# Third layer's passes of a graph-network kernel: each batch's incidence in two transfers instead of one

## The chip, the cores and the metric

The kernel is one program on one core of a Trainium2 chip. The metric is device time of one launch in microseconds (us); lower is better.

## What is computed

Four message-passing layers run over one graph of 6,250 nodes and 200,000 edges (sorted by target), 64 features a node. Each layer normalises the nodes, runs its own network and adds the result to `x`:

```python
h = jnp.maximum(_layernorm(x, axis=-1), 0.0)
x = x + _L2_gnn_ref(h, edge_index, edge_weight, ...)      # the third layer
...
def gcn_conv(x, W, b, src, dst, ew, num_nodes):           # called twice in it
    deg = jax.ops.segment_sum(ew, dst, num_segments=num_nodes) + 1.0
    dinv = jax.lax.rsqrt(deg)
    norm = dinv[src] * ew * dinv[dst]
    h = x @ W
    agg = jax.ops.segment_sum(norm[:, None] * h[src], dst, num_segments=num_nodes)
    return agg + h * (1.0 / deg)[:, None] + b
```

The change is in the segment sum of `gcn_conv`, so it runs twice: once in each of the third layer's two convolutions. The fourth layer has two sums of the same kind, in code that the change does not touch.

## The kernel before

**The product.** The sum over edges is a product of the node table (6,272 x 64, held in SBUF as 49 node tiles of 128 rows, `buf.table`) and a weighted incidence matrix that the first layer has written to HBM (`dr["inc2"]`, f32). Edges are taken in tiles of 128, and a tile's targets lie in a window of 3 to 8 nodes, so an edge tile needs only `win` columns of the matrix, for each of 49 node tiles. In the kernel's words: a **unit** is 6 edge tiles, laid out in HBM as 49 node tiles by 6 x `win` columns; a **batch** is 24 edge tiles (4 units, windows of 3, 4 or 5) or 12 edge tiles (2 units, windows of 6, 7 or 8). TensorE adds up the 49 node tiles of a batch into one PSUM bank (`m.ps[2 + n.h]`, L1843; even node tiles into the upper half of the partitions, odd ones into the lower), 98 matmul instructions in the trace, since an f32 product is issued as two. VectorE then adds the bank's windows into the node array `m.E` (L1883), one window after the other, at places that it loads from a table.

**The pass.** One call of `weighted_sums` is a **pass** of 70 batches. The first 56 alternate: an even batch of 24 tiles comes from the front steps, an odd one of 12 tiles from the rear steps. Four of them are one turn `i` of a loop (`weighted_slots`), i = 0 to 13. The last 14 batches (`TailBatch`) have 12 tiles each. I name four stages of a pass: **A** is i = 0 to 6 (28 batches: windows of 3 in front, 6 behind, 1764 KB a batch), **B** is i = 7 to 11 (20 batches: 1764 to 2940 KB), **C** is i = 12 and 13 (8 batches: 2940 and 2352 KB in turn) and **D** the last 14 (2352 KB each).

**The late groups.** A quarter of the edges, the late part, is not in the stored matrix: 98 groups of 512 edges. GpSimd gathers their source rows by four indirect DMAs a group (L578) into six slots in turn. VectorE and ScalarE build one-hot columns (L1868, L1814, L1817), TensorE multiplies (L1850) into bank 4 or 5, and VectorE adds the window (L1892). The batches of a turn carry 2, 1, 2 and 1 groups, a tail batch one.

**The buffers.** `buf.inc` has two halves, h = 0 for even batches and 1 for odd ones. All incidence transfers are issued from SP's queue (L1796). The order is kept by rings, semaphores on which one engine counts up what it has finished (`Ring.inc`) and another waits (`Ring.done`): `used` counts batches whose 49 node tiles TensorE has read, so SP waits for batch n - 2 before it issues batch n into the same half; `landed[h]` counts a half's transfers; `summed` counts batches that VectorE has added, and TensorE waits for batch n - 2 there before it writes the bank again; `seg` and `late_added` do the same for the groups.

`SPLIT` is 25. The fourth layer's `stored_sums` brings its incidence (bf16) in two pieces too, node tiles 0 to 24 and 25 to 48, issued at L2282.

Of the kernel before, what the change touches and what calls it, by code (L numbers as in the profile page):

```python
# [24 lines left out]
P = 128  # L25
N = 6250
E = 200000
D = 64
DE = 32
NT = -(-N // P)  # L30
# [25 lines left out]
UNIT_TILES = 2 * PER_GROUP  # L56
# [32 lines left out]
WEIGHTED_BATCH = max(s.cols for s in STEPS) * NT  # L89
# [39 lines left out]
SPLIT = NT // 2 + 1  # L129
# [13 lines left out]
def ds(start, size):  # L143
    return bass.ds(start, size)


def bc(ap, shape):
    return ap.to_broadcast(shape)
# [440 lines left out]
def first_ids(nc, m, act, idx_set, first=0, slots=U):  # L589
    for u in range(slots):  # L590
        nc.scalar.copy(m.idx[:, u, :], m.src[:, (first + u) * J:(first + u + 1) * J]).then_inc(idx_set, 1)
# [1144 lines left out]
def weighted_slots(eng, body):  # L1736

    def batch(n):  # L1740
        if n < 0:
            return None
        if n >= 4 * PAIRS + TAIL:
            return None
        if n >= 4 * PAIRS:
            return TailBatch(n - 4 * PAIRS)
        i, k = n // 4, n % 4
        return WeightedBatch(i, k, rear_step(i) if k % 2 else front_step(i))

    for first, last, front, rear in segments():  # L1750
        for k in range(4):
            n = 4 * first + k
            body(batch(n), batch(n - 1), batch(n - 2))
        if last > first + 1:
            with eng.Fori(first + 1, last) as i:
                at = lambda k: WeightedBatch(i if k >= 0 else i - 1, k % 4, (front, rear)[k % 2])
                for k in range(4):
                    body(at(k), at(k - 1), at(k - 2))
    for n in range(4 * PAIRS, 4 * PAIRS + TAIL + 1):
        body(batch(n), batch(n - 1), batch(n - 2))  # L1760
# [5 lines left out]
def weighted_sums(nc, m, dr, name):  # L1766

    buf = WeightedBuffers(m)
    st = Stage(nc, name)
    gathered = st.keep(m.gathered)
    idx_set, turns, ids_set, chain, weights_set = (
        st.sem(n) for n in ("ids_set", "gather_turns", "id_row_set", "tile_added", "weights_set"))  # L1780
    landed = [st.sem(f"incidence_in{h}") for h in range(2)]
    plain, oh, seg, used, late_added, summed = (Ring(st, n) for n in (
        "plain_onehot", "onehot", "segments", "incidence_used", "late_added", "batch_summed"))
    ids = m.ps[6][:, 0:WIN]

    def incidence(n):
        return buf.inc[:, n.h, 0:n.size]

    with nc.Block() as block:
        @block.sync  # L1790
        def _(sp):
            def share(n, old, older):
                if not n:
                    return
                used.done(sp, n.b, 2)
                sp.dma_start(incidence(n), dr["inc2"][:, ds(n.at, n.size)]).then_inc(landed[n.h], 16)  # L1796

            weighted_slots(sp, share)

        @block.gpsimd  # L1800
        def _(pool):
            gather_program(nc, m, pool, buf.rows, dr["tab2"], idx_set, seg, gathered, turns, NG - WEIGHTED_LATE, SLOTS)

        @block.scalar
        def _(act):
            oh.start(act)
            first_ids(nc, m, act, idx_set, WEIGHTED_LATE, SLOTS)

            def share(n, old, older):
                if not n:  # L1810
                    return
                for g in n.groups:
                    plain.done(act, g.q)
                    nc.scalar.copy(m.near[:, g.b, 0:J], m.ew[:, g.tiles()]).then_inc(weights_set, 1)  # L1814
                    act.wait_ge(weights_set, g.q + 1)
                    for j in range(J):
                        last = nc.scalar.activation(m.onehot[:, g.b, j, :], m.hi1[:, g.b, j, :], ACT.Copy,  # L1817
                                                    scale=m.near[:, g.b, j:j + 1])
                    oh.inc(last)
                for g in n.groups:  # L1820
                    if g.has_next():
                        g.gathered(act, gathered)
                        nc.scalar.copy(m.idx[:, g.u, :], m.src[:, g.tiles(SLOTS * J)]).then_inc(idx_set, 1)

            weighted_slots(act, share)

        @block.tensor
        def _(pe):
            for r in (seg, used):
                r.start(pe)  # L1830

            def share(n, old, older):
                if not n:
                    return
                units = n.tiles // UNIT_TILES
                inc = incidence(n).rearrange("p (a t c) -> p a t c", a=units, t=NT)
                pe.wait_ge(landed[n.h], n.b * 8 + (16 - 8 * n.h))
                if older:
                    summed.done(pe, older.b)
                for t in range(NT):  # L1840
                    half = slice(0, D) if t % 2 == 0 else slice(D, P)
                    out = m.ps[2 + n.h][half, 0:n.cols].rearrange("p (a c) -> p a c", a=units)
                    last = nc.tensor.matmul(out, buf.table[:, t, :], inc[:, :, t, :], start=(t < 2), stop=(t >= NT - 2))  # L1843
                used.inc(last)
                for g in n.groups:
                    oh.done(pe, g.q)
                    late_added.done(pe, g.q, 2)
                    g.gathered(pe, gathered)
                    for j in range(J):
                        last = nc.tensor.matmul(m.ps[4 + g.b][0:D, 0:WIN], buf.rows[:, g.u * J + j, :],  # L1850
                                                m.onehot[:, g.b, j, :], start=(j == 0), stop=(j == J - 1))
                    seg.inc(last)

            weighted_slots(pe, share)

        @block.vector
        def _(v):
            for r in (plain, late_added, summed):
                r.start(v)
            nc.vector.tensor_copy(ids, m.iota[:, 0:WIN]).then_inc(ids_set, 1)  # L1860
            v.wait_ge(ids_set, 1)

            def share(n, old, older):
                if n:
                    for g in n.groups:
                        oh.done(v, g.q, 2)
                        seg.done(v, g.q, 2)
                        plain.inc(nc.vector.tensor_tensor(  # L1868
                            m.hi1[:, g.b], bc(ids.unsqueeze(1), [P, J, WIN]),
                            bc(buf.late[:, ds(g.q, 1), :].rearrange("p a j -> p (a j)").unsqueeze(2), [P, J, WIN]),  # L1870
                            ALU.is_equal))
                if not old:
                    return
                win, last = old.win, old.tiles - 1
                summed.done(v, old.b, 1)
                places = window_bases(nc, v, m.tile_i, old.tile(0), 12)
                v.sem_clear(chain)
                used.done(v, old.b)
                for k in range(last + 1):
                    if k and k % 12 == 0:  # L1880
                        places = window_bases(nc, v, m.tile_i, old.tile(k), 12)
                    at = ds(places[k % 12], win)
                    add = nc.vector.tensor_tensor(m.E[:, at], m.E[:, at], m.ps[2 + old.h][:, k * win:(k + 1) * win], ALU.add)  # L1883
                    add.then_inc(chain, 1)
                    if k:
                        add.wait_op(chain, k, "sem-ge")
                bases = window_bases(nc, v, m.base_i, old.groups[0].q + WEIGHTED_LATE, len(old.groups))
                v.wait_ge(chain, last + 1)
                for g, base in zip(old.groups, bases):
                    seg.done(v, g.q)  # L1890
                    late_added.done(v, g.q, 1)
                    late_added.inc(nc.vector.tensor_tensor(m.E[0:D, ds(base, WIN)], m.E[0:D, ds(base, WIN)],  # L1892
                                                           m.ps[4 + g.b][0:D, 0:WIN], ALU.add))
                late_added.done(v, old.groups[-1].q)
                v.sem_inc(summed.s, 1)

            weighted_slots(v, share)
            summed.done(v, WEIGHTED_BATCHES - 1)

    st.close()  # L1900
# [791 lines left out]
```

## Time and profile before

| what | value |
|---|---|
| three runs | 6716.19, 6719.29, 6729.53 us; median 6719.29 |
| the profiled execution's own time | 6720.69 us |
| its span | 6718.9 us |
| TensorE matmuls busy | 5202.3 us (77%) |
| VectorE busy | 4366.8 us (65%) |
| GpSimd busy | 4367.0 us (65%) |
| the two third-layer passes in the trace | 4504.1 to 5058.4 and 5178.0 to 5735.6 us, first to last batch |
| incidence matmuls (L1843) in them | 683.8 us busy, 110.4 us idle before them |

The span is the trace's first to last instruction; what lies around it is 1.8 us. The engines work at once, so shares do not add up. A wait is the idle time of an engine just before an instruction, put down to the event that ended it. "GB/s" is what all DMA queues moved in a stretch, "DMA" or "DMA share" how busy the core's 16 DMA engines were on average. "PEclk" is the granted TensorE clock as a share of full speed; a single stretch is at 0.50 (1.2 GHz) or 1.00 (2.4 GHz).

### The profile page before, as it was taken

The numbers are of one execution on the slowest core, as the hardware profiler recorded it, in microseconds if no ns is written. First come the engines' busy times: TensorE is split into PE (matmuls) and PEld (weight loads), VectorE is DVE, ScalarE is ACT, GpSimd is POOL, SyncE is SP. The second block draws the span as 40 slices with busy tenths as digits, with TensorE's granted clock in tenths as the row PEclk, the third lists the DMA queues.
The fourth block names the chain that finished last, engine by engine and source line by source line (L and its number), as shares of the span: only waits on it lengthen the run. The fifth ranks groups of instructions, "written<-read, shape, count | busy, mean of one in ns | idle before, by whom it ended". The sixth has DMA issues, their size and how long they took to land. (4 is left out here: it accounts for less than half of the span.)

```text
span 6718.9 us, 171421 instructions
## 1 busy us (share of the span) xinstructions
PE 5202.3 (77%) x50340; PEld 4007.4 (60%) x50340; DVE 4366.8 (65%) x14512; ACT 2158.6 (32%) x7206; POOL 4367.0 (65%) x4479
## 2 busy tenths in 40 slices
PE   5788899978788688888888888866764677388686
PEld 3677777755555355655556666546763677277475
DVE  7888888888899556666666665445434543555555
ACT  2333444444454133334445553232211221100100
POOL 0677777777777077777777777727752775077374
PEclk9999999677788599999999998878886888699798
DMA  2555555666666234344444554337882788288585
GB/s 69 150 152 154 160 168 173 184 196 199 208 226 222 66 104 107 107 107 119 119 128 142 157 159 112 76 105 264 308 325 98 270 302 319 85 317 284 179 302 158
DMA packets 491056, 1189.12 MB, mean 177 GB/s; under 512 B 224848, under 2 KB 259022, under 8 KB 461780
## 3 DMA queue, kind: packets, MB, share of 16 engines
q1 hardware_dynamic: 282778, 678.93, 29.3%
q0 software_dynamic: 167936, 262.17, 17.0%
q10 hardware_dynamic: 40032, 244.07, 9.3%
q8 instruction: 172, 2.82, 0.2%
q14 instruction: 138, 1.13, 0.0%
HBM read 916.33 MB, written 265.18 MB: 176 GB/s over the span
## 5 line engine op out<-in xcount | busy, mean ns | idle before, releaser
L578 POOL DMA_INDIRECT node_arrays<-tab,gather_ids x3920 | 3814.6, 973 | 1426.1 <-issue 1139.6
L1000 PE MATMUL bank<-node_arrays 128*128 128x147 bf16 (+5 forms) x3528 | 705.0, 376 | 257.6 <-ACT node_arrays L952 253.0
L1843 PE MATMUL bank<-node_arrays 128*64 128x72 f32 (+3 forms) x13720 | 683.8, 267 | 110.4 <-DMA node_arrays<-inc 110.4
L1531 PEld LDWEIGHTS bank<-identity,node_arrays 128*80 128x80 f32 x3136 | 391.1, 162 | 582.1 <-DMA node_arrays<-tab,gather_ids 503.0
L1843 PEld LDWEIGHTS bank<-node_arrays 128*64 128x64 f32 x13720 | 659.8, 160 | 117.0 <-DMA node_arrays<-inc 113.4
L1556 DVE TENSOR_SCALAR node_arrays<-node_arrays,window_node_ids 64x512 f32<-64x512 int32 x392 | 202.6, 517 | 777.2 <-PE bank L1531 422.7
L1013 PE MATMUL bank<-onehot,node_arrays 128*128 128x64 f32 x3136 | 663.0, 381 | 45.5 <-ACT onehot L966 40.8
L1531 PE MATMUL bank<-identity,node_arrays 128*80 128x128 f32 x3136 | 465.4, 296 | 267.9 <-DMA node_arrays<-tab,gather_ids 266.9
L1000 PEld LDWEIGHTS bank<-node_arrays 128*128 128x128 bf16 x3528 | 411.0, 132 | 435.3 <-ACT node_arrays L952 248.3
L1013 PEld LDWEIGHTS bank<-onehot,node_arrays 128*128 128x128 f32 x3136 | 596.5, 284 | 92.8 <-ACT onehot L966 59.0
L1036 DVE SCALAR_TENSOR_TENSOR node_arrays<-bank,near_tile_columns 128x384 bf16<-128x384 f32 x1176 | 648.4, 602 | 3.4
L578 POOL DMA_INDIRECT edge_weights<-tab,gather_ids x512 | 483.1, 943 | 257.2 <-issue 142.9
L1883 DVE TENSOR_TENSOR node_arrays<-node_arrays,bank 128x3 f32 (+4 forms) x2352 | 376.3, 160 | 347.8 <-PE bank L1843 120.8
L1453 ACT CAST node_arrays<-bank 128x343 bf16<-128x343 f32 (+2 forms) x896 | 452.8, 540 | 17.4 <-PE bank L1494 14.9
L1517 PE MATMUL bank<-w_w_m,node_arrays 96*128 96x64 f32 x3136 | 455.4, 291 | 3.7 <-ACT node_arrays L1475 0.7
L966 ACT ACTIVATE onehot<-node_arrays,gates 128x64 f32<-128x64 bf16 x1568 | 417.4, 343 | 120.6 <-ACT node_arrays L952 114.3
L1528 PE MATMUL bank<-node_arrays 96*80 96x512 f32 x784 | 424.5, 624 | 35.3 <-DMA node_arrays<-in_ea_T 35.1
L971 ACT ACTIVATE gates<-gate_inputs,w_cb 128x4 f32<-128x4 f32 x392 | 116.6, 297 | 1005.9 <-DVE gate_inputs L1076 992.1
L2316 PE MATMUL bank<-node_arrays 128*128 128x224 bf16 (+2 forms) x3332 | 350.8, 267 | 108.6 <-DVE node_arrays L2382 67.5
L1517 PEld LDWEIGHTS bank<-w_w_m,node_arrays 96*128 96x128 f32 x3136 | 400.5, 200 | 35.6 <-ACT node_arrays L1475 9.6
L2382 DVE TENSOR_TENSOR node_arrays<-node_arrays,bank 128x7 f32 (+2 forms) x1792 | 293.1, 164 | 165.9 <-issue 51.8
L2316 PEld LDWEIGHTS bank<-node_arrays 128*128 128x128 bf16 x3332 | 300.1, 102 | 153.4 <-DVE node_arrays L2382 54.1
(274 smaller groups left out, 8109.1 us busy)
## 6 DMA issues: line engine op xcount, KB each, us to landing
node_arrays<-inc SPq DMA_DIRECT2D x52, 2352.0 KB
node_arrays<-inc SPq DMA_DIRECT2D x60, 1764.0 KB
node_arrays<-in_dst_rows SPq DMA_DIRECT2D x784, 128.0 KB
node_arrays<-tab,gather_ids POOLq DMA_INDIRECT x3936
inc<-node_arrays ACTq DMA_DIRECT2D x36, 1176.0 KB
node_arrays<-inc SPq DMA_DIRECT2D x28, 1400.0 KB
node_arrays<-inc SPq DMA_DIRECT2D x28, 1344.0 KB
node_arrays<-inc SPq DMA_DIRECT2D x12, 2940.0 KB
```

Of the source, the lines that this page charges most:

```text
L578: nc.gpsimd.indirect_dma_start(rows[:, u * J + j, :], None, table, bass.IndirectOffsetOnAxis(ap=m.idx[:, u, j:j + 1], axis=0)).then_inc(ga ...
L966: last = nc.scalar.activation(m.onehot[:, g.b, j, :], oh1[:, g.b, j, :], ACT.Copy, scale=m.kgate[:, g.b, j:j + 1])
L1000: last = nc.tensor.matmul(build_banks[j][:, 0:g.stretch.width], scaled[g.b][:, j, k, :], mark[:, g.b, j, 0:g.stretch.width], start=(k == 0 ...
L1013: last = nc.tensor.matmul(m.ps[2 + g.b][:, 0:WIN], rows[:, g.u * J + j, 0:2 * D], m.onehot[:, g.b, j, :], start=(j == 0), stop=(j == J - 1))
L1036: nc.vector.scalar_tensor_tensor(out=scaled[g.b][:, j], in0=bc(ids.unsqueeze(1), [P, 3, P]), scalar=lo[:, j:j + 1], in1=bc(near_w[:, g.hal ...
L1453: kept.inc(nc.scalar.copy(unit(g, g.half, g.u * s.per_group + j), build_banks[j % 2][:, 0:s.width].rearrange("p (t c) -> p t c", c=s.win)))
L1517: last = nc.tensor.matmul(m.ps[2 + g.b][:, j * D:(j + 1) * D], m1[:, g.b, j * P:(j + 1) * P], w["w_m2"][:], start=True, stop=True)
L1528: nc.tensor.matmul(z, left[:, g.b, :], right[:, g.b, :], start=True, stop=False)
L1531: last = nc.tensor.matmul(z[:, j * P:(j + 1) * P], rows[:, g.u * J + j, :], m.ident[:], start=False, stop=(j == J - 1))
L1843: last = nc.tensor.matmul(out, buf.table[:, t, :], inc[:, :, t, :], start=(t < 2), stop=(t >= NT - 2))
L1883: add = nc.vector.tensor_tensor(m.E[:, at], m.E[:, at], m.ps[2 + old.h][:, k * win:(k + 1) * win], ALU.add)
L2316: last = nc.tensor.matmul(out, buf.table[:, t, 0:2 * D], inc[part][:, :, k, :], start=(t == 0), stop=(t == NT - 1), skip_group_check=True)
```

## The change

A batch's incidence comes by two transfers, node tiles 0 to 24 and 25 to 48. Each has its own place in the buffer half, its own landing semaphore and its own release: TensorE waits for the first piece, does its 25 node tiles, counts `used` up, waits for the second, does 24 and counts again. SP waits for each piece of batch n - 2 by itself. In HBM a piece is no longer one run a partition, since a unit's 49 node tiles are cut: it is 4 or 2 runs a partition.

```diff
-    landed = [st.sem(f"incidence_in{h}") for h in range(2)]
+    landed = [[st.sem(f"incidence_in{h}{part}") for part in range(2)] for h in range(2)]
+    pieces = (slice(0, SPLIT), slice(SPLIT, NT))
+    piece_at = (0, SPLIT * (WEIGHTED_BATCH // NT))
...
-    def incidence(n):
-        return buf.inc[:, n.h, 0:n.size]
+    def incidence(n, part):
+        units, cols = n.tiles // UNIT_TILES, UNIT_TILES * n.win
+        size = units * cols * len(range(NT)[pieces[part]])
+        return buf.inc[:, n.h, piece_at[part]:piece_at[part] + size].rearrange("p (a t c) -> p a t c", a=units, c=cols)
...
-                used.done(sp, n.b, 2)
-                sp.dma_start(incidence(n), dr["inc2"][:, ds(n.at, n.size)]).then_inc(landed[n.h], 16)
+                source = dr["inc2"][:, ds(n.at, n.size)].rearrange("p (a t c) -> p a t c", a=n.tiles // UNIT_TILES, t=NT)
+                for part, at in enumerate(pieces):
+                    used.done(sp, 2 * n.b + part, 4)
+                    sp.dma_start(incidence(n, part), source[:, :, at, :]).then_inc(landed[n.h][part], 16)
...
-                inc = incidence(n).rearrange("p (a t c) -> p a t c", a=units, t=NT)
-                pe.wait_ge(landed[n.h], n.b * 8 + (16 - 8 * n.h))
-                if older:
-                    summed.done(pe, older.b)
-                for t in range(NT):
-                    half = slice(0, D) if t % 2 == 0 else slice(D, P)
-                    out = m.ps[2 + n.h][half, 0:n.cols].rearrange("p (a c) -> p a c", a=units)
-                    last = nc.tensor.matmul(out, buf.table[:, t, :], inc[:, :, t, :], start=(t < 2), stop=(t >= NT - 2))
-                used.inc(last)
+                for part, at in enumerate(pieces):
+                    inc = incidence(n, part)
+                    pe.wait_ge(landed[n.h][part], n.b * 8 + (16 - 8 * n.h))
+                    if older and part == 0:
+                        summed.done(pe, older.b)
+                    for k, t in enumerate(range(NT)[at]):
+                        half = slice(0, D) if t % 2 == 0 else slice(D, P)
+                        out = m.ps[2 + n.h][half, 0:n.cols].rearrange("p (a c) -> p a c", a=units)
+                        last = nc.tensor.matmul(out, buf.table[:, t, :], inc[:, :, k, :], start=(t < 2), stop=(t >= NT - 2))
+                    used.inc(last)
...
-                used.done(v, old.b)
+                used.done(v, 2 * old.b + 1)
```

TensorE's rows at the end of a pass, before: two of stage D's batches, the first row of each with its waits. A semaphore is printed under the name of the first owner of its number: `setup_h_turned` and `setup_ln_h` are here `landed[0]` and `landed[1]`, `setup_rows_in` is `summed`.

```order
L1843 MATMUL bank<-node_arrays 64x96 [waits setup_rows_in,setup_h_turned]
L1843 MATMUL bank<-node_arrays 64x96 x48
L1850 MATMUL bank<-onehot,node_arrays 64x64 [waits gathered2,setup_zero_out,setup_ln_var]
L1850 MATMUL bank<-onehot,node_arrays 64x64 x3
L1843 MATMUL bank<-node_arrays 64x96 [waits setup_rows_in,setup_ln_h]
L1843 MATMUL bank<-node_arrays 64x96 x48
```

The same place in the changed kernel. `setup_h_turned` and `setup_ln_h` are now the two pieces of half 0, `setup_ln_std` and `setup_ln_var` those of half 1, and `setup_back` is `summed`.

```order
L1850 MATMUL bank<-node_arrays 64x96 [waits setup_back,setup_h_turned]
L1850 MATMUL bank<-node_arrays 64x96 x24
L1850 MATMUL bank<-node_arrays 64x96 [waits setup_ln_h]
L1850 MATMUL bank<-node_arrays 64x96 x23
L1857 MATMUL bank<-onehot,node_arrays 64x64 [waits gathered0,setup_dve,setup_x_in]
L1857 MATMUL bank<-onehot,node_arrays 64x64 x3
L1850 MATMUL bank<-node_arrays 64x96 [waits setup_back,setup_ln_std]
```

The 49 products stand where they stood, in the same order. A second wait, for the landing of the second piece, now stands ahead of the 26th.

SP's rows at the turn from stage C to stage D, before (elements a partition):

```order
L1796 DMA node_arrays<-inc 128x5880
L1796 DMA node_arrays<-inc 128x4704
L1755 REGISTER_ALU
L1755 COMPARE_AND_BRANCH
L1796 DMA node_arrays<-inc 128x4704 x14
```

And in the changed kernel, from the last transfers of the loop to the first three batches of stage D (partitions x runs x elements of a run):

```order
L1802 DMA node_arrays<-inc 128x2x1200
L1802 DMA node_arrays<-inc 128x2x1152
L1755 REGISTER_ALU
L1755 COMPARE_AND_BRANCH
L1802 DMA node_arrays<-inc 128x2x1200
L1802 DMA node_arrays<-inc 128x2x1152
L1802 DMA node_arrays<-inc 128x2x1200
L1802 DMA node_arrays<-inc 128x2x1152
L1802 DMA node_arrays<-inc 128x2x1200
L1802 DMA node_arrays<-inc 128x2x1152
```

Each transfer has become two, in the order of the batches and with nothing else between them.

## Rows read from the trace of the kernel before

**Rows 1.** The page's costliest groups: line, operation, count, busy us, mean ns, idle before.
```profile
L1843 PE MATMUL bank<-node_arrays 128*64 128x72 f32 (+3 forms) x13720 | 683.8, 267 | 110.4 <-DMA node_arrays<-inc 110.4
```

**Rows 2.** Windows: stages A, B, C, D of both passes; busy (instructions), clock, DMA share, GB/s.
```profile
4504.09:4714.06 209.97, 136.84 (x3080) 133.84 (x3081) 103.79 (x574) 57.66 (x247) 158.78 (x169) 0.85 0.73 268
4714.06:4876.85 162.79, 116.11 (x2205) 113.52 (x2203) 76.98 (x423) 40.41 (x182) 123.09 (x131) 0.84 0.84 316
4876.85:4948.24 71.39, 51.71 (x880) 50.47 (x880) 30.11 (x168) 14.95 (x70) 48.29 (x52) 0.86 0.85 327
4948.24:5058.36 110.12, 80.24 (x1479) 78.72 (x1480) 35.75 (x194) 17.40 (x75) 34.75 (x37) 0.85 0.79 288
5178.03:5386.60 208.57, 138.53 (x3079) 135.20 (x3079) 103.53 (x574) 56.25 (x242) 157.69 (x168) 0.84 0.75 275
5386.60:5552.43 165.83, 117.80 (x2205) 115.51 (x2204) 77.79 (x427) 42.96 (x190) 125.31 (x134) 0.83 0.81 307
5552.43:5623.29 70.86, 53.38 (x880) 52.10 (x880) 29.57 (x163) 14.01 (x67) 47.60 (x51) 0.83 0.84 323
5623.29:5735.60 112.31, 81.68 (x1479) 80.41 (x1480) 35.95 (x195) 17.79 (x77) 34.91 (x37) 0.83 0.78 285
```

**Rows 3.** Waits in stage A of the first pass: us in total, times, longest.
```profile
PE bank L1850 <- DMA node_arrays<-tab,gather_ids: 58.5, 16, 6.9
POOL node_arrays L578 <- issue: 49.4, 162, 0.3
```

**Rows 4.** Timeline of TensorE in stage A, the same place of two turns.
```profile
4602.53 0.98 PE L1850 MATMUL bank<-onehot,node_arrays 128*64 128x64 f32 x7 [6.60 <-DMA node_arrays<-tab,gather_ids]
...
4632.54 0.98 PE L1850 MATMUL bank<-onehot,node_arrays 128*64 128x64 f32 x7 [6.44 <-DMA node_arrays<-tab,gather_ids]
```

**Rows 5.** Waits in stage D of the first pass.
```profile
PE bank L1843 <- DMA node_arrays<-inc: 31.2, 11, 4.5
```

**Rows 6.** Timeline of TensorE in stage D: start, length, idle before and what ended it.
```profile
4995.62 5.99 PE L1843 MATMUL bank<-node_arrays 128*64 128x96 f32 x98 [3.65 <-DMA node_arrays<-inc]
...
5003.29 4.34 PE L1843 MATMUL bank<-node_arrays 128*64 128x96 f32 x98 [1.22 <-DMA node_arrays<-inc]
...
5020.34 5.62 PE L1843 MATMUL bank<-node_arrays 128*64 128x96 f32 x98 [4.44 <-DMA node_arrays<-inc]
...
5051.12 7.24 PE L1843 MATMUL bank<-node_arrays 128*64 128x96 f32 x98 [3.15 <-DMA node_arrays<-inc]
```

**Rows 7.** Timeline of SP in stage D: two issues into the same buffer half.
```profile
4986.95 0.33 SPq L1796 DMA_DIRECT2D node_arrays<-inc  x1
...
5001.64 0.33 SPq L1796 DMA_DIRECT2D node_arrays<-inc  x1
```

**Rows 8.** Timelines of TensorE and VectorE in stage C, one pair of batches.
```profile
4920.73 1.03 PE L1850 MATMUL bank<-onehot,node_arrays 128*64 128x64 f32 x15
...
4928.98 0.65 PE L1850 MATMUL bank<-onehot,node_arrays 128*64 128x64 f32 x8 [3.04 <-issue]
...
4922.59 2.30 DVE L1883 TENSOR_TENSOR node_arrays<-node_arrays,bank 128x5 f32 x12 [0.70 <-issue]
...
4929.09 0.21 DVE L1892 TENSOR_TENSOR node_arrays<-node_arrays,bank 64x64 f32 x1 [0.21 <-DVE node_arrays L1892]
```

**Rows 9.** Windows at the start of the fourth layer's first pass, columns as in rows 2.
```profile
5880.00:5910.00 30.00, 25.80 (x367) 24.65 (x368) 9.86 (x55) 0.77 (x4) 20.75 (x22) 0.83 1.00 375
5910.00:5940.00 30.00, 24.55 (x338) 22.98 (x336) 16.32 (x92) 1.16 (x6) 22.64 (x24) 1.00 1.01 368
```

**Rows 10.** L2282, SP's issues in the fourth layer: ns min/median/max.
```profile
L2282 SPq DMA_DIRECT2D node_arrays<-inc x136: 340/373/594, 5879.5 to 6630.9; - x136
```

**Rows 11.** L1843 alone in two windows of stage D: PE, PEld, clock, DMA, GB/s.
```profile
5051.12:5057.15 6.03, 6.03 (x76) 6.03 (x78) 0.50 0.01 3
4987.22:4991.51 4.29, 4.29 (x98) 4.10 (x98) 1.00 0.90 306
```

**Rows 12.** The page's DMA issues: count, KB each, us from issue to landing.
```profile
tab<-node_arrays SPq DMA_DIRECT2D x3, 800.0 KB, 4.3
```

## The prediction

> **What bounds the passes now.** The change touches only the third layer's two passes, 554 and 558 us of the 6720.69 us profiled. The page's costliest groups come first: the incidence matmuls are 683.8 us busy and have 110.4 us of idle time before them, all put down to the incidence transfer [rows 1]. So at most some 110 us of visible wait hangs on that transfer. The windows by stage say where. A turn of the loop has six late groups, 24 gathers. In stage A of the second pass GpSimd does 168 of them in 208.57 us, 1.24 us each [rows 2], and in stage A of the first its longest wait is 0.3 us, the gap between any two of its gathers: it never stops [rows 3]. TensorE stands at the same place of two turns at 4602.53 and 4632.54 us, 30.0 us apart, both times released by a gather [rows 4]. Seven turns at 30.0 make 210.0 us, and the stage takes 209.97. Stage A is GpSimd's.
>
> By the same 30.0 us a turn, stage B (5 turns) would take 150 us and takes 162.79 and 165.83; stage C (2 turns) 60 and takes 71.39 and 70.86; stage D has 14 groups, 56 gathers, 70 us, and takes 110.12 and 112.31 [rows 2]. So something else sets the pace from B on. In D it is plain: TensorE waits 11 times for the incidence in the first pass, 31.2 us [rows 5], and nearly every batch begins on a landing [rows 6].
>
> The DMA engines are not full there either: 0.78 and 0.79 of their time, 285 and 288 GB/s, against 0.85 and 327 GB/s at most in any stage [rows 2]. The cause is a loop. SP issues an even batch at 4986.95, its matmuls start at 4995.62 (8.67 us later), run 5.99 us, and only then, at 5001.64, is the next transfer into this half issued [rows 6, 7]. That is 14.66 us around the loop, while the bytes of two batches (2 x 2.41 MB) would take 13.8 us at 350 GB/s. While TensorE reads a half, that half takes nothing in.
>
> **What the change removes.** In D a piece is 1.2 MB, 3.4 us at 350 GB/s. TensorE can start when the first piece is there, about 3.4 us sooner: 8.67 - 3.4 = 5.3 us after the issue; 25 of 49 node tiles take 2.2 to 3.1 us (4.34 to 5.99 a batch, rows 6). A piece's loop is then about 8 us, and four pieces' bytes are 13.8 us. The loop no longer sets the pace, the bytes do.
>
> The rate is the unknown. From below it is 327 GB/s, the best stage of this layer [rows 2]. From above it is 375 and 368 GB/s, what the fourth layer's halved transfers (runs of 2.7 to 2.8 KB) move when the share is 1.00 [rows 9]. Stage D's runs will be 4.6 to 4.8 KB, C's 2.9 to 4.8 KB, so the row of the fourth layer is near in size. I take 350, the middle: full queues, but with gathers and waits for VectorE between.
>
> *Stages C and D.* Bytes moved: 71.39 x 327 + 110.12 x 288 = 55.1 MB in the first pass, 70.86 x 323 + 112.31 x 285 = 54.9 MB in the second [rows 2]. At 350 GB/s that is 157.3 and 156.9 us. After the last landing there is half a batch of matmuls, 3.5 us (half of the last one's 7.24, rows 6), and a group, 0.6 us [rows 8]: 161.4 and 161.0 us. Before: 181.5 and 183.2. **Gain 20 + 22 us.** Bounds: at 327 GB/s 9 + 11, at 375 GB/s 31 + 33.
>
> *Stage B.* The floor is GpSimd's 150 us. The bytes do not bind: 162.79 x 316 = 51.4 MB, 147 us at 350. But VectorE stands in the loop. After a front batch's matmuls (its groups at 4920.73) VectorE adds 24 windows and two groups, the last at 4929.09. TensorE's group of the odd batch stands idle until 4928.98, 8.25 us on; I read that as a wait for VectorE's first group add, which frees its bank [rows 8]. Then 0.65 us of group and the next front batch's matmuls, 4.4 to 6.9 us: 13.3 to 15.8 us a pair, 26.6 to 31.6 a turn. Three bounds lie at 29 to 31 us, so I take 31 a turn, 155 us. **Gain 8 + 11 us**, between 0 and 13 + 16. In C the same chain (two turns, 63 us at the long end) stays below its bytes.
>
> *Stage A.* **0**: what the split saves is hidden under GpSimd's gathers, which nothing here touches. If that cover were gone, A's transfers would decide: 28 batches of 1.81 MB are 145 us at 350 GB/s, under 210, so half pieces or whole make no difference there.
>
> **What it adds.** 140 more issues on SP's queue, 0.33 to 0.37 us each [rows 7, 10]; SP has nothing else in a pass and waits for TensorE most of it, so 0. If they were on the path, 140 x 0.37 would be 52 us. TensorE gets 140 more waits and semaphore counts, no matmul; where the second piece has landed they cost next to nothing. Where it has not, the late groups of the batch stand behind the waiting matmul, and GpSimd's slots behind them; but before, all 49 node tiles stood behind that same last byte. VectorE waits for the second count, the same moment as before. The shorter runs are priced by rows 9. I take 0 for these together.
>
> **The sum.** 20 + 22 + 8 + 11 = 61 us off 6720.69 gives 6660 us. That execution lies 1.4 us above the median of the runs, so the same for the median within the rounding: **6660**. The bounds together: 20 us off (6700) and 92 off (6629).
>
> On the size of a transfer the Trainium skill (DMA: Bandwidth & Descriptors, sections on the anatomy of one DMA and on bandwidth) speaks against the change: about 2.0 us are fixed in each DMA whatever its size, and one should batch to at least 1 MiB; stage A's pieces, 864 and 900 KB, fall below that. This case's nearest row, an 800 KB store in 4.3 us [rows 12], fits it, being 2.1 us longer than its bytes at 375 GB/s. By the page's figures a whole D batch is 2.0 + 5.5 us and two pieces one after the other 2.0 + 2.8 each, 9.6 us, if nothing overlaps; the sum above takes all of it as overlapped.
>
> **The rivals.**
> *1. Only D gains.* The chain over VectorE, or the gathers, takes the place of the wait in B and C. D alone: 110.12 x 288 = 31.7 MB and 32.0 MB, 90.6 and 91.5 us at 350 GB/s, plus 4.1: 15 + 17 us, **6689**. For it: rows 8, three bounds within 2 us. Against: C's bytes at 327 GB/s are themselves a bound that eases. 0.16.
> *2. The transfer is no faster.* If 0.79 to 0.85 of share is all this mix of gathers and long reads gives, TensorE waits for the same bytes. Only the last half batch of each pass is saved, 2 x 3.5 us: **6714**. Against: rows 9. 0.06.
> *3. The other side: the clock.* TensorE now works in bursts of 2 to 3 us with gaps between. At the granted 0.50 a D matmul takes 79 ns (76 in 6.03 us), at 1.00 44 ns [rows 11]. Were the clock low throughout, a batch would be 98 x 79 = 7.7 us and a group at 1.0 [rows 8], 8.7 against (110.12 - 7.2) / 13 = 7.9 now: 12 us a pass in D. In C the 120 columns of a front batch, by the ratio, make 9.7 us, a pair 9.7 + 7.7 + 2.0 = 19.4 against 17.8, 6 us a pass: **6757**. It decides once a batch costs TensorE more than 7.9 us. Against: after an idle 1.22 us the matmuls ran 4.34 us, full speed, and 5.62 and more only after 3.15 us or longer [rows 6]; the forecast leaves under 2 us idle a batch, in two parts. 0.05.
> *4. A fixed cost that does not overlap.* If the 2.1 us around a transfer [rows 12] fell between two pieces, the 22 more transfers of C and D would cost 46 us a pass, **6813**. Against: rows 9, share 1.00 with halved transfers. It is the page's rule taken as a mechanism of this kernel. 0.03.
>
> **Chances.** The forecast 0.70; its own range is 6630 to 6690. I leave out rivals 2 to 4 on the high side, which with a little of rival 1 makes under 0.2, and range from 6632 to 6700. A change under 0.2% (13 us) is about what a measurement of this kernel can't tell from none. Faster by more: 0.86 (forecast, rival 1). Within: 0.06 (rival 2). Slower: 0.08 (rivals 3, 4).
>
> **What would show it.** Stage A at 208 to 211 us in both passes; D down to 92 to 98 us at a DMA share above 0.9 and 320 GB/s or more; SP's issues in pairs, each following half a batch of matmuls; in D most idle times of TensorE under 2 us, and most batches at the full clock; B between 150 and 160. I am wrong if D's share stays at 0.79 (rival 2), if the granted clock over D falls to 0.6 (rival 3), if equal gaps of 2 us stand between landings (rival 4), or if B and C stay as they are while TensorE's waits move to VectorE or the gathers (rival 1).

## The result: 6656.7 us, and the profile after

Three runs of the changed kernel took 6652.77, 6656.7 and 6665.93 us, median **6656.7** against 6719.29 before: the ratio is 0.9909, with an interval of 0.9891 to 0.9927. Run again beside the kernel before it, it gave 0.9889 (0.9865 to 0.9913). Both put it about 1% faster, by 61 and 75 us; the forecast was 6660.

The page's group of the incidence matmuls, answering to [rows 1]: the idle time before them that the incidence ends is down from 110.4 to 72.0 us, and the matmuls themselves are 31 us shorter, with as many of them.

```profile
L1850 PE MATMUL bank<-node_arrays 128*64 128x72 f32 (+3 forms) x13720 | 653.1, 260 | 72.3 <-DMA node_arrays<-inc 72.0
```

The windows by stage of the changed kernel, A to D of the first pass and A to D of the second, columns as in [rows 2]:

```profile
4517.85:4729.49 211.64, 142.52 (x3079) 139.60 (x3081) 103.74 (x574) 57.64 (x247) 160.14 (x170) 0.82 0.82 272
4729.49:4878.70 149.21, 111.56 (x2204) 110.07 (x2203) 76.52 (x420) 40.49 (x176) 112.65 (x121) 0.86 0.96 336
4878.70:4939.83 61.13, 47.49 (x885) 46.51 (x884) 30.38 (x168) 16.77 (x72) 46.20 (x50) 0.94 1.03 382
4939.83:5034.39 94.56, 69.58 (x1482) 65.40 (x1480) 36.44 (x196) 18.80 (x78) 47.84 (x51) 1.00 0.96 349
5152.85:5364.53 211.68, 142.26 (x3079) 139.76 (x3079) 103.81 (x574) 56.70 (x242) 160.15 (x170) 0.81 0.82 272
5364.53:5514.51 149.98, 109.53 (x2205) 107.77 (x2204) 76.61 (x421) 41.82 (x182) 113.40 (x121) 0.87 0.96 338
5514.51:5574.24 59.73, 47.41 (x885) 46.42 (x884) 30.31 (x167) 16.49 (x71) 45.10 (x49) 0.94 1.02 379
5574.24:5670.30 96.06, 70.92 (x1482) 66.70 (x1480) 36.43 (x196) 18.70 (x78) 48.41 (x52) 0.98 0.95 346
```

Read row by row against [rows 2]: A is 2 to 3 us longer, B 14 and 16 us shorter, C 10 and 11, D 16 and 16. B and C now stand at 29.8 to 30.6 us a turn, the pace of GpSimd's gathers. In A the clock fell from 0.85 and 0.84 to 0.82 and 0.81 and its matmuls are busy 4 to 6 us longer. D of the first pass has gone from a DMA share of 0.79 and 288 GB/s to 0.96 and 349, and its TensorE clock from 0.85 to 1.00.

The timeline of TensorE in D of the changed kernel shows how, answering to [rows 6]. A batch is now 50 and 48 matmul instructions at full speed, in this stretch each with a wait of 0.7 to 0.8 us before it. Before, three of the four batches shown had waits of 3 to 4.5 us and then ran slow:

```profile
4952.18 2.36 PE L1850 MATMUL bank<-node_arrays 128*64 128x96 f32 x50 [0.84 <-DMA node_arrays<-inc]
4955.33 2.20 PE L1850 MATMUL bank<-node_arrays 128*64 128x96 f32 x48 [0.79 <-DMA node_arrays<-inc]
4957.37 0.63 PE L1857 MATMUL bank<-onehot,node_arrays 128*64 128x64 f32 x8
4958.72 2.36 PE L1850 MATMUL bank<-node_arrays 128*64 128x96 f32 x50 [0.72 <-DMA node_arrays<-inc]
4961.88 2.20 PE L1850 MATMUL bank<-node_arrays 128*64 128x96 f32 x48 [0.80 <-DMA node_arrays<-inc]
```

And SP's queue in the same stretch, answering to [rows 7]. The two pieces of one batch's half go out 3.0 us apart, the first 0.03 us after the 50th matmul instruction and not after the 98th:

```profile
4954.57 0.37 SPq L1802 DMA_DIRECT2D node_arrays<-inc  x1
...
4957.57 0.37 SPq L1802 DMA_DIRECT2D node_arrays<-inc  x1
```

The waits of D's first pass, answering to [rows 5]: 25 waits instead of 11, but shorter ones, 1.0 us on average.

```profile
PE bank L1850 <- DMA node_arrays<-inc: 25.0, 25, 2.9
```

**Where the rest of the difference lies.** The two passes together are 78 us shorter in this profile (554.3 + 557.6 to 516.5 + 517.4), but the span only 64. What stands ahead of the first pass, code that the change does not touch, took 13.8 us more in this execution (first incidence matmul at 4517.85 instead of 4504.09 us). The first experiment asks whether that belongs to the change.

### The profile page after: what moved, and what is told of

Read it like the earlier page. It is cut to its first block and busy times, and to the rows that moved or that the text cites. A ratio compares the mean times of both kernels' runs of the same rounds, so it can differ in the third digit from the quotient of the medians.

```text
span 6654.9 us, 171789 instructions
## 1 busy us (share of the span) xinstructions
PE 5181.3 (78%) x50340; PEld 3988.0 (60%) x50340; DVE 4366.6 (66%) x14512; ACT 2165.6 (33%) x7206; POOL 4375.1 (66%) x4479
## 5 line engine op out<-in xcount | busy, mean ns | idle before, releaser
L1850 PE MATMUL bank<-node_arrays 128*64 128x72 f32 (+3 forms) x13720 | 653.1, 260 | 72.3 <-DMA node_arrays<-inc 72.0
L1850 PEld LDWEIGHTS bank<-node_arrays 128*64 128x64 f32 x13720 | 624.0, 155 | 81.6 <-DMA node_arrays<-inc 81.3
```

What stands on the lines that cost most here:

```text
L1850: last = nc.tensor.matmul(out, buf.table[:, t, :], inc[:, :, k, :], start=(t < 2), stop=(t >= NT - 2))
```

## Experiments

The table has every profile's stages, of the first and second pass in us, where "start" is the first incidence matmul; the ratio is to the kernel before, timed beside it, with its interval. C and D are given together, since what C leaves in the queue shortens D.

| kernel | start | A | B | C + D | pass | ratio |
|---|---|---|---|---|---|---|
| before | 4504.1 | 210.0, 208.6 | 162.8, 165.8 | 181.5, 183.2 | 554.3, 557.6 | 1 |
| changed | 4517.9 | 211.6, 211.7 | 149.2, 150.0 | 155.7, 155.8 | 516.5, 517.4 | 0.9909 (0.9891 to 0.9927) |
| changed, again | 4504.4 | 212.3, 212.1 | 150.3, 149.2 | 153.7, 154.8 | 516.3, 516.1 | 0.9889 (0.9865 to 0.9913) |
| release late | 4508.2 | 211.3, 211.1 | 151.0, 150.9 | 158.7, 161.3 | 521.1, 523.3 | 0.9907 (0.9879 to 0.9935) |
| start late | 4518.8 | 209.1, 208.7 | 152.2, 154.9 | 168.5, 163.8 | 529.9, 527.4 | 0.9940 (0.9922 to 0.9959) |
| both late | 4504.2 | 208.2, 208.9 | 167.6, 159.8 | 190.6, 188.5 | 566.4, 557.2 | 1.0029 (1.0011 to 1.0046) |
| three pieces | 4505.8 | 212.8, 212.1 | 150.2, 150.8 | 156.2, 157.1 | 519.2, 519.9 | 0.9894 (0.9876 to 0.9912) |
| groups between | 4498.0 | 232.9, 233.8 | 169.8, 170.4 | 157.8, 157.7 | 560.4, 561.8 | 1.0022 (1.0007 to 1.0036) |
| two gathers | 4530.9 | 203.6, 203.4 | 153.6, 152.3 | 148.7, 149.0 | 505.9, 504.6 | 0.9863 (0.9840 to 0.9886) |
| groups spread | 4503.4 | 195.1, 195.9 | 154.3, 155.2 | 159.7, 160.4 | 509.1, 511.5 | 0.9890 (0.9871 to 0.9909) |
| groups first | 4497.9 | 212.4, 213.1 | 155.2, 155.6 | 158.0, 158.1 | 525.6, 526.8 | 0.9923 (0.9894 to 0.9951) |
| two gathers, first | 4522.8 | 205.9, 206.0 | 157.8, 155.5 | 151.9, 152.6 | 515.6, 514.1 | 0.9876 (0.9847 to 0.9904) |
| spread, first | 4503.0 | 198.8, 197.8 | 157.9, 158.5 | 163.8, 162.5 | 520.4, 518.8 | 0.9896 (0.9873 to 0.9919) |
| two gathers, half the windows | 4517.7 | 145.1, 145.4 | 125.0, 125.1 | 143.1, 143.0 | 413.2, 413.5 | 0.9602 (0.9558 to 0.9646) |

### The changed kernel once more

No edit.

> The changed kernel once more, unaltered. Its profile showed both third-layer passes together 78 us shorter (516.5 and 517.5 us against 554.3 and 557.6) and the layers ahead of the first pass 13.8 us longer (4517.85 against 4504.09 us to the first incidence matmul); its median was 63 us below the one before. Theory 1: the time ahead of the passes varies by execution, since no code there changed; then this execution's first pass starts anywhere between 4500 and 4520 us, the passes take 515 to 519 us again, and the ratio to the kernel before comes out near 0.989. Rival: the change itself lengthens what stands ahead of it (placement of code or semaphores); then the first pass starts at 4515 us or later again and the ratio stays at 0.991.

The first pass starts at 4504.4 us this time and the passes take 516.3 and 516.1 us: theory 1. The same kernel has started at 4517.9 and at 4504.4 us, so the 13.8 us are no part of the change. Over all fourteen profiles, whose code ahead of the passes computes the same, the start lies anywhere from 4498 to 4531 us. The three kernels with half of the gathers are among the late ones (4518 to 4531 us); with one profile each, that can't be told from chance. So single profiles are to be compared by their passes. The four passes of the changed kernel agree within 1.3 us, those of "both late" differ by 9. Swings ahead of the passes go into every ratio, whose interval is 32 us wide here.

### Early start and early release, one at a time

*Release late*: both pieces are counted as read behind the last matmul.

```diff
-                    used.inc(last)
+                last.then_inc(used.s, 2)
```

> Two transfers and two landings as in the changed kernel, but TensorE counts both pieces as read only after the 49th node tile. So the early start stays and the early release is undone. Theory 1 (the loop through a buffer half is only just too long, either cut brings it under the bytes): a half's loop in the last stage is 5.3 us from issue to the first piece, 3.4 us to the second and 2.2 us of matmuls after it, 11 us against 13.8 us of bytes for two batches, so the last stage still takes 95 to 99 us and the whole stays within 15 us of the changed kernel. Rival (the early release is what fills the queue): at least half of the gain goes, 6690 us or more, and the last stage takes 103 us or more at a DMA share near 0.85.

*Start late*: both landings are awaited ahead of the first matmul.

```diff
+                for part in range(2):
+                    pe.wait_ge(landed[n.h][part], n.b * 8 + (16 - 8 * n.h))
                 for part, at in enumerate(pieces):
                     inc = incidence(n, part)
-                    pe.wait_ge(landed[n.h][part], n.b * 8 + (16 - 8 * n.h))
```

> Two transfers and the early release, but TensorE waits for both landings before the first matmul of a batch. The early start is undone. Theory 1: the first piece's loop is 8.7 us to the second landing plus 2.2 to 3 us for 25 node tiles, 11 to 12 us against 13.8 us of bytes: the last stage takes 95 to 101 us, the whole is within 20 us of the changed kernel. Rival (only both together do it): the last stage takes 103 us or more and half of the gain goes.

*Both late*: both of these edits.

> Two transfers of shorter runs and 140 more issues, but one wait for both landings ahead of a batch and one release behind it, so nothing of the early start or early release is left: the price of the split alone. Theory 1: the passes fall back to what they took before (554 and 558 us), plus 0 to 6 us each for the shorter runs, so 6715 to 6735 us. Rival (the gain comes from having more transfers in the queue, not from when halves start and come free): the passes stay below 535 us and the whole below 6690 us.

D of the first pass in the three kernels, in this order, by windows (release late, start late, both late):

```profile
4933.72:5029.25 95.53, 69.63 (x1482) 65.39 (x1480) 36.47 (x196) 18.25 (x78) 45.03 (x48) 1.00 0.97 348
```

```profile
4946.49:5048.70 102.21, 73.98 (x1483) 72.60 (x1483) 36.42 (x196) 18.25 (x78) 41.27 (x44) 0.91 0.90 314
```

```profile
4954.46:5070.58 116.12, 82.67 (x1479) 81.58 (x1480) 36.01 (x195) 17.95 (x77) 34.96 (x38) 0.82 0.80 278
```

The share falls from 0.97 over 0.90 to 0.80. Release late keeps D at 95.5 us in the first pass and gives back 12 us over both passes (1044.4 against 1032.4 in the run beside it): the early start alone is enough to keep the queue fed in D, as theory 1 had it. Start late misses theory 1's size: D is 102.2 and 97.1 us, the passes give back 25 us, and by the ratio 0.5% of the 1.1% is gone: the median is 40 us above the changed kernel run again, where at most 20 was expected. Of the rival's two signs one is there (about half of the gain in the whole is gone) and one is not (D stays below 103 us). By the passes, either half of the change alone brings more than half of their gain (68 and 55 of the 80 us between the kernel before and the changed one run again), so the rival that asked for both together falls. The early start looks like the more valuable one, by 13 us of passes in one profile each; the two ratios' intervals overlap.

Both late is the split without its use. The passes are 12 us longer than before in sum, all of it in the first, where 0 to 6 was expected of each; the ratio is 0.3% on the slow side (1.0011 to 1.0046, 7 to 31 us). That is the whole price of 140 more issues and shorter runs in this arrangement, and the gain is not one of having more transfers.

### A finer cut

```diff
-    pieces = (slice(0, SPLIT), slice(SPLIT, NT))
+    pieces = (slice(0, 17), slice(17, 33), slice(33, NT))
...
-                    used.done(sp, 2 * n.b + part, 4)
+                    used.done(sp, 3 * n.b + part, 6)
...
```

> A batch's incidence in three transfers (17, 16 and 16 node tiles), each landing and released on its own; runs shorter by a third. Theory 1 (after the change stages A to C run at GpSimd's gathers and the last stage at the bytes, share 0.96): nothing is left for a finer cut; A 209 to 213, B 149 to 152, C 59 to 63, D 93 to 98 us in both passes, the whole within 10 us of the changed kernel. Rival (the last stage still loses time at the loop through a buffer half): D falls to 90 us or less.

Every stage is as theory 1 had it, D at 96.2 and 96.3 us. A third piece brings nothing: what holds D now are its bytes.

### The late groups between the pieces

```diff
                     used.inc(last)
-                for g in n.groups:
-                    oh.done(pe, g.q)
...
+                    for g in (n.groups if part == 0 else []):
+                        oh.done(pe, g.q)
...
```

> The changed kernel with a batch's late groups multiplied between its two pieces instead of behind them, as the fourth layer does. Theory 1: in D the groups (0.6 us) fill part of the wait for the second piece, but the bytes set the stage, so D stays at 93 to 97 us; in A to C a wait for a gather now holds back the second piece's release, with the queue not full there, so 0 to 5 us longer. The whole within 10 us of the changed kernel. Rival (TensorE's order still costs in D): D 91 us or less.

This is a clear miss. Stage A is 233 us, its first turn 40 us and the others about 32 instead of 30, and the whole gain is gone. D alone is 88.3 and 88.8 us, the rival's sign, but C is 8 to 9 us longer, and C and D together are 157.8 and 157.7 us, 2 us longer than in the changed kernel's first profile. The queue's state was not the point in A and B; TensorE's order was. As I read it, a wait for the groups in the middle also holds back the second half of the product, and with it VectorE's windows, behind which the next groups' banks come free. The waits in A of this kernel (us, times, longest) fit that: TensorE waits ahead of the groups for no transfer, and ScalarE for VectorE. GpSimd keeps its pace; it works through 187 gathers in A, 19 more than A's own 168, so it runs ahead of TensorE:

```profile
ACT near_columns L1820 <- DVE onehot_src L1875: 104.2, 17, 8.3
...
PE bank L1857 <- issue: 44.1, 12, 5.1
DVE node_arrays L1890 <- PE bank L1850: 30.0, 16, 2.4
POOL node_arrays L578 <- issue: 29.9, 97, 0.7
```

### Is stage A GpSimd's?

*Two gathers*: a group gathers two of its four tiles (`each` is 2 in the third layer's passes), and TensorE multiplies these two twice.

```diff
-        for j in range(J):
+        for j in range(each):
...
-        eng.wait_ge(sems[self.u], self.i * (16 * J) + 16 * J)
+        eng.wait_ge(sems[self.u], self.i * (16 * 2) + 16 * 2)
...
-                        last = nc.tensor.matmul(m.ps[4 + g.b][0:D, 0:WIN], buf.rows[:, g.u * J + j, :],
+                        last = nc.tensor.matmul(m.ps[4 + g.b][0:D, 0:WIN], buf.rows[:, g.u * J + j % 2, :],
```

> The changed kernel with two instead of four gathers a late group in the third layer: the two left out are not replaced, TensorE multiplies the first two tiles' rows twice, so half of the late groups' source rows are wrong and the output with them; TensorE's and VectorE's work is the same. Theory 1 (stages A to C are paced by GpSimd at 30.0 us a turn): a turn now needs 15 us of GpSimd, so A to C fall to the next bound, the bytes or VectorE's chain: A 145 to 175 us instead of 212, B 138 to 150, C 58 to 66; D, which the bytes set, stays at 92 to 96. Both passes together at least 80 us shorter. Rival (TensorE or VectorE, not GpSimd, pace stage A): A stays above 200 us.

GpSimd's work in A is halved and A falls from 212 us only to 203.6. The rival holds: the gathers are one bound of A, and another stands 4% below it. The windows of A and B:

```profile
4530.92:4734.55 203.63, 138.38 (x3080) 135.51 (x3081) 103.42 (x573) 52.73 (x242) 85.73 (x91) 0.84 0.80 276
4734.55:4888.12 153.57, 113.59 (x2203) 112.13 (x2203) 76.65 (x421) 39.21 (x180) 56.57 (x60) 0.84 0.85 312
```

TensorE's timeline there, two successive pairs of batches: the same place of the pair at 4645.40 and 4660.62, 15.2 us apart, with 4.6 us of idle time that no DMA ends.

```profile
4645.40 0.98 PE L1857 MATMUL bank<-onehot,node_arrays 128*64 128x64 f32 x7 [4.63 <-issue]
...
4660.62 0.98 PE L1857 MATMUL bank<-onehot,node_arrays 128*64 128x64 f32 x7 [4.64 <-issue]
```

VectorE's timeline of the same pair has 36 window adds (6.9 us), three group adds and three column builds, and about 1 us idle before each load of twelve places. The first group add, at 4660.31, ends 0.1 us before TensorE's groups go on:

```profile
4654.06 2.28 DVE L1890 TENSOR_TENSOR node_arrays<-node_arrays,bank 128x3 f32 x12 [1.00 <-issue]
4657.30 2.27 DVE L1890 TENSOR_TENSOR node_arrays<-node_arrays,bank 128x3 f32 x12 [0.96 <-DVE node_arrays L1890]
4660.31 0.21 DVE L1899 TENSOR_TENSOR node_arrays<-node_arrays,bank 64x64 f32 x1 [0.74 <-DVE node_arrays L1890]
```

*Groups first*, on the changed kernel, and *two gathers, first*, with both edits: VectorE's group adds go ahead of the windows.

```diff
                 v.sem_clear(chain)
+                bases = window_bases(nc, v, m.base_i, old.groups[0].q + WEIGHTED_LATE, len(old.groups))
+                for g, base in zip(old.groups, bases):
+                    seg.done(v, g.q)
...
                 used.done(v, 2 * old.b + 1)
...
-                for g, base in zip(old.groups, bases):
-                    seg.done(v, g.q)
...
```

> The changed kernel with VectorE's work of a batch in another order: the late groups are added first, the 12 or 24 windows behind them. It shortens the loop that the two-gather run laid open: TensorE's groups wait for the bank that VectorE's group add frees, and that add stood behind 24 window adds (a pair of batches took 15.2 us with half of the gathers gone). Theory 2 (A to C have two bounds side by side, 30.0 us a turn of gathers and about 29 us a turn of this loop): with the loop shortened the gathers still hold 30.0 us a turn, so the passes stay at 510 to 518 us and the whole within 10 us of the changed kernel. Rival (the loop alone is the bound, the gathers follow it): a turn falls below 28 us and a pass below 500 us.

> Two instead of four gathers a late group, as in the two-gather run (half of the late groups' source rows are wrong, and the output with them), and VectorE's group adds first. Both bounds of theory 2 are lifted at once: A falls from 203.6 us to 150 to 185 us and B from 153 to below 148, a pass below 480 us. Rival (something else holds A near 29 us a turn, say the window adds themselves or ScalarE's columns): A stays above 195 us.

Theory 2's remedy fails. With all the gathers A does not move (212.4), but B and C are 5 to 6 and 7 to 9 us longer than in the changed kernel run again, so the passes are above the expected 510 to 518 us. With half of the gathers A is 205.9, not below 185: the rival's sign. The wait has moved: TensorE now waits 9 times, 39.7 us in 120, for the count of summed batches ahead of a new batch, where before it stood ahead of the groups. The waits of "two gathers, first", 4600 to 4720 us:

```profile
POOL node_arrays L578 <- PE bank L1857: 61.8, 8, 8.9
...
PE bank L1850 <- DVEq L1902: 39.7, 9, 5.1
```

Whichever add comes first, TensorE waits for VectorE's round of a pair. So I asked about the length of the round itself. *Two gathers, half the windows*:

```diff
-                win, last = old.win, old.tiles - 1
+                win, last = old.win, old.tiles // 2 - 1
```

> The two-gather run (half of the late groups' source rows left out) with only the first half of each batch's windows added by VectorE, 12 of 24 and 6 of 12; the other half of the windows is left out of the output. The kernel with the groups first went the other way, so this asks again what holds stage A at 203.6 us when GpSimd has only half of its work. Theory 3 (VectorE's own row of adds, table loads and waits for TensorE, about 15 us a pair of batches, stands beside the gathers' 15.0): a pair loses 18 adds at 0.19 us and a table load of about 1 us, 4.4 us; the bytes of a pair then hold 10.4 us at 340 GB/s: A takes 145 to 175 us, B 135 to 150. Rival (TensorE, ScalarE's columns or the landing of the gathers hold a turn at 29 us): A stays above 195 us.

```profile
4517.73:4662.80 145.07, 120.57 (x3080) 113.10 (x3080) 64.48 (x329) 53.10 (x243) 85.56 (x91) 0.99 1.04 375
4662.80:4787.84 125.04, 101.02 (x2201) 94.88 (x2201) 47.52 (x243) 40.14 (x185) 57.27 (x61) 1.00 1.03 390
```

A falls to 145 us and B to 125, both at a DMA share of 1.03 to 1.04: theory 3 in A, at the low end of its range, and B below its range, its bytes moving at 390 GB/s. So stage A has three bounds: the gathers (212 us), VectorE's round with TensorE (about 204) and the bytes (about 145). VectorE shows 51% busy in A with two gathers all the same; its round is long through the waits inside it. Half the windows with all the gathers was not tried.

### The groups spread to where GpSimd is idle

The first four batches carry no late group, and the tail carries 20 instead of 14, so that GpSimd works while the bytes hold D.

```diff
-        self.groups = [WeightedGroup(i, u) for u in ((0, 1), (2,), (3, 4), (5,))[k]]
+        first_turn = isinstance(i, int) and i == 0
+        self.groups = [] if first_turn else [WeightedGroup(i - 1, u) for u in ((0, 1), (2,), (3, 4), (5,))[k]]
...
-        self.groups = [WeightedGroup(PAIRS + t // SLOTS, t % SLOTS)]
+        start = SLOTS * (PAIRS - 1)
+        self.groups = [WeightedGroup(q // SLOTS, q % SLOTS) for q in range(start + TAIL_GROUPS * t // TAIL, start + TAIL_GROUPS * (t + 1) // TAIL)]
...
```

> The changed kernel with the late groups moved back by one turn: the first four batches of a pass carry none, the next 52 carry 78, the last 14 carry 20 instead of 14 (one or two each). All the work is kept. Theory 1 (GpSimd paces A to C and idles in D, the bytes pace D and have room in A): the first turn takes about 20 us instead of 31, A to C end when GpSimd has gathered 78 instead of 84 groups, and GpSimd works through to the end: 98 groups at 5.0 us are 490 us, and a pass takes 492 to 502 us instead of 516, the whole 25 to 45 us less than the changed kernel. Rival (20 groups in D make the gathers or VectorE the bound there): D takes 110 us or more and the pass stays at 512 us or more.

> The late groups moved back by one turn as in the spread run, and VectorE's group adds first; all the work is kept. Theory 2: the spread run's turns of 31 to 33 us in B and C were the VectorE loop, and with it shortened GpSimd works through: 98 groups at 5.0 us, a pass of 492 to 503 us instead of 509 to 511, the whole at 6595 to 6620 us. Rival (the bytes bind in B and C as well, since the queue now has no slack from GpSimd's pace): a pass stays at 506 us or more.

A is 17 us shorter and D bears six more groups without harm (95.3 and 95.5 us), but B and C are 4 to 6 us longer each, and a pass takes 509.1 and 511.5 us: 5 to 7 us less than the changed kernel's, not 14 to 24. The expectation had only GpSimd in it and left out VectorE's round. By the ratios (0.9890 and 0.9889) no difference from the changed kernel can be told. With the groups first it is 520.4 and 518.8 us, a miss too. The rival's sign (506 us or more) is there in both passes, but not its cause: the DMA share was 0.88 in B and 0.94 in C, not full. The other kernels with that order are as slow there.

## Why the prediction was right, and which terms were mis-sized

**The mechanism in D** was right. The loop through a buffer half was cut, the share rose to 0.96, the clock to 1.00. SP's issues follow half a batch of matmuls. Release late and start late show both parts of it, both late shows that nothing else in the change does it, and three pieces shows that the bytes took over.

**C and D: the rate was set too low.** I took 350 GB/s and 161 us; measured were 155.7 and 155.8 us, 153.7 and 154.8 the second time. By the prediction's own working, 55.1 MB in 155.7 - 4.1 us is 363 GB/s; by the changed kernel's rows the two stages moved 56.4 MB, so the rate was higher still. The gain was 26 and 27 us instead of 20 and 22. The forecast gave queues with gaps between; C shows 1.03 and 382 GB/s, above even the fourth layer's rows [rows 9].

**B: the step that failed** is "three bounds lie at 29 to 31 us, so I take 31 a turn". Measured were 149.2 and 150.0 us, 29.8 and 30.0 a turn, the floor by GpSimd, a gain of 14 and 16 us for my 8 and 11: the upper bound of the forecast, and just outside the 150 to 160 us that it named as a sign. VectorE's chain was real, but the forecast let it stand above the gathers. Its long end, 6.93 us for a front batch's matmuls, came from one batch at a granted clock of 0.77. The two-gather run has the chain at about 29 us a turn over stage A, below the gathers' 30.0. In its B, at a clock of 0.84, it is 30.7 a turn, near my 31, while the changed kernel's B stood at 29.8 and 0.86. So the chain's length is not one figure, and why it came out shorter in the changed kernel stays open.

**A: near in its number, only half right in its reason.** It stayed, 2 to 3 us longer, at 211.6 and 211.7 us where 208 to 211 was the sign named; most of that is its beginning, since in the first pass the first matmul came 4.8 us after the first issue (at 4513.07) and no longer 7.3 (after 4496.80), while the first gathers came no sooner. But "stage A is GpSimd's" told of one of two bounds 4% apart. Had the change been to the gathers, the same sentence would have promised tens of microseconds that are not there.

**What it adds** was taken at 0. Both late puts it at 12 us over both passes, 0 to 12 for each; in the changed kernel's A and B it lies under the gathers. The forecast's 61 us and the measured 63 agree better than their parts, and that is partly luck: the passes gave 78 to 80, and the first profile had 13.8 us of chance ahead of them.

**The rivals.** Only D gains: no, B and C gave 24 and 27 us between them. The transfer no faster: no, 349 for 288 GB/s. The clock: over D the other way. With waits of 1.0 us on average it stood at 1.00, with the long waits of the kernel before and of "both late" at 0.85 and 0.82, and the incidence matmuls are 31 us less busy in all. A fixed cost that does not overlap: no. In D the pieces land one behind the other at a share of 0.96, whatever lies around each transfer. The Trainium skill (DMA: Bandwidth & Descriptors, the anatomy of one DMA) gives about 2.0 us of fixed cost to one DMA, a fit made on transfers that GpSimd issues, while SP issues these. By that figure, if nothing overlapped, the 44 more transfers of C and D would have cost 88 us, an estimate; C and D became 53 us shorter instead.

## What to carry to other kernels

A double buffer whose halves are filled and read whole loses the time of reading as time for filling. Where TensorE waits for landings while the DMA engines are not full (shares of 0.78 to 0.85 here, in B to D), compare one half's loop (issue to landing, reading, reissue) with the bytes of two; a cut in two pieces, with a landing and a release each, was worth 1% of the whole here, and a cut in three no more. Before a stage is called an engine's, halve that engine's work in it: the next bound may stand 4% below, in a loop between two engines neither of which is full (VectorE 51% and TensorE 68% busy here).

## What the runs showed of the hardware

- Runs of 4.6 to 4.8 KB cost the DMA engines next to nothing against 18.8 KB: D moved 288 GB/s at a share of 0.79 and then 349 at 0.96, 365 and 364 for a full share. Runs of 1.7 to 3.6 KB did: A moved 268 at 0.73 and then 272 at 0.82, 367 and 332, 10% less for the same share. B and C, with runs between these, lie between: 376 and then 350, 385 and then 371.
- In the run with half the windows one core's queues moved 375 and 390 GB/s over 145 and 125 us, with gathers among the transfers.
- Untouched code ahead of the passes varied by 33 us over fourteen executions, 0.5% of the span.
- With half of the gathers, B and C were 3 and 4 us longer than with all of them (153 against 150, 64.8 against 59 to 61), at a lower TensorE clock in C (0.84 against 0.94 to 0.97). Why stays open.
